# Token mixing of the next tile moved into the section before it, the first input issued first, and bonus sums by four quarter-array products

## What was changed

Mixing a section earlier, other setup, quarter products, other orders.

- The two mixing steps of TensorE and VectorE and the additions of GpSimd become steps of `norm` (letter L), so those of tile i+1 run in section i. VectorE writes its differences to two halves of the value tile of the tile's own parity instead of `tmp` and `vdf`.
- The bonus sum uses four 64 x 64 products, each on another quarter of the array, instead of two 128 x 128 products; VectorE writes the second half of `rk` with its two partition halves exchanged.
- The first input is issued before the constants. The memsets go from VectorE to GpSimd, the fill of `AM` from VectorE to ScalarE, and there are two setup semaphores instead of one.
- The orders of sections -1 and 0 get strings of their own (`FIRST`), and the other strings are new.

```diff
+ORDER = {"pe": ("FNNKOOFNNOKNOVNNNKNNVKRRRKBNNBVNNNNBBNBBNBNBNBBVBBEBNVBBNBBVBBBNBBNBXBBXBBNXBNBXBBXBBBLBBNXBXBXBBXBBN"
+            "LXXXLLX"),
+         "act": ("NFKFFFFFFDDVKNKNVKKRKEOOBRKBVKRXDXXBVBNNBNBBVVBXBBXBVBBBBBVBNBBLBBXBLLXBBBXBBXNXLX"),
+         "dve": ("OBOOBBBNBBBBBOBBOBBDBDBNDBBDKDDKKDKNEDDXEEBXBNXBXBXEXXXBEXBNXXBXXBLXBBXXXXBLXXBXNBXXXXXBXXXBLLXXXBBX"
+             "XLLLLLLLL"),
+         "pool": ("DBEXEFKXBBBBLLBBBBLLLLLLLL")}
+FIRST = {"pe": ("NNNNNFKNFVNNKNNNNNNNNNVKKRNNNNNNNNNNKVVVVRREXXXXXXLXXXNLLLXXX"),
+         "act": ("FKFFFFDDKFVFKKVKKREKKXXDRXVNNNNVRVVVLXNVNXXXXLNLXXLNX"),
+         "dve": ("NNNDDDDDDDKKDKKDXELXXEELXXXXXXXXXXXXNXXXEXXXXEXXXNXXXLLXXXXXLLLLLLXLNL"),
+         "pool": ("DFEXEKLLXLLLLLLLL")}
...
+        def part_of(par, n):
+
+            z = VU[par][:, 4 * (n % 2):4 * (n % 2) + 4, :].rearrange("p q c -> p (q c)")
+            return z.rearrange("p (h n) -> p h n", h=NH)
...
-                streams, order = {}, LAST if tn is None and tf is None else ORDER
+                streams, order = {}, LAST if tn is None and tf is None else FIRST if tb is None and to is None else ORDER
...
                 project(o[:, :], w1, xm).then_inc(*ring.fill((t, "mixin")))
                 yield "mixin"
-
-            def mixing(t):
                 pe.wait_ge(*mixh_ready(t))
                 four = [early_room(t, (t, "mix0", n), mixed(t, 2 * n + 1)) for n in range(4)]
...
                 yield "mix1"
+
+            def mixing(t):
                 o = early_room(t, (t, "lora"), lora_ready(t))
...
-                for h in range(NH):
-                    o = room((t, "rk", h), bonus_ready(t, h + 1))
-                    pe.matmul(o[:, :], bd, rk[:, h, :], start=True, stop=True).then_inc(*ring.fill((t, "rk", h)))
+                both = [room((t, "rk", h), bonus_ready(t, h + 1)) for h in range(NH)]
+                for p in (0, 64):
+                    for h, o in enumerate(both):
+                        p2 = 64 * h ^ p
+                        m = pe.matmul(o[p2:p2 + 64, :], bd[p:p + 64, p:p + 64], rk[p:p + 64, h, :], start=True, stop=True)
+                        if p:
+                            m.then_inc(*ring.fill((t, "rk", h)))
...
             act.dma_start(W[:, :], d["W"]).then_inc(s_w, 16)
+            for i in range(2):
+                act.activation(AM[i][:, :, :], am0.unsqueeze(1).to_broadcast([128, NP, 256]), ACT.Copy).then_inc(s_set, 1)
...
-            def mixing(t):
-                if t:
-                    dve.wait_ge(*ring.full((t - 1, "KT", NK - 1)))
+                if t == 0:
+                    dve.wait_ge(s_set, NSET)
+                    dve.wait_ge(s_clear, NCLEAR)
+                elif t >= 2:
+                    dve.wait_ge(*y_done(t - 2))
                 for k, (n, h) in enumerate(MIXED):
-                    _, _, maa, w = MIX[n]
+                    _, _, maa = MIX[n]
+                    w = part_of(par, n)
...
+                    if t and k == 4:
+                        pool.wait_ge(*ring.full((t - 1, "A", NK - 2)))
                     pool.wait_ge(*mixed(t, k + 1))
                     pool.tensor_tensor(columns(dst[:, h, :]), columns(w[:, h, :]), x_now_of(par, h), ALU.add).then_inc(*moved.up)
...
+            load_x(0)
             sp.dma_start(con[:, :], d["con"][:, 0:384]).then_inc(s_init, 16)
...
-            sp.wait_ge(s_set, NSET)
+            sp.wait_ge(s_clear, NCLEAR)
```

More of the change, by code:

```diff
@@ L51 @@
 CTOT = _at
[L53 to L61, removed]
+ORDER = {"pe": ("FNNKOOFNNOKNOVNNNKNNVKRRRKBNNBVNNNNBBNBBNBNBNBBVBBEBNVBBNBBVBBBNBBNBXBBXBBNXBNBBXBBXBBBLBBNXBXBBXBBN"
+            "LXXXLLX"),
[7 more added lines that the diff above has]
+         "pool": ("DFEXEKLLXLLLLLLLL")}
+LAST = {"pe": ("NOOONONNNNNNNNNBBNNNBBBBBNBBBBBNBBBBBNBBBBBNBBBNBBNBBBBBNBBBBBNBBBNBBNNNNN"),
+        "act": ("NONNOBBNBBBBBBBBNBBBBBBBBBNBBBBBBBBNN"),
+        "dve": ("BOOOBBBBBBBBBBBBBBBBONONNBBBBBBBBBBBNBBBBBNBN"),
         "pool": ("BBBBBBBBB")}
@@ L208, in program @@
         spare = Ring(spare_bank, [semaphore(f"spare_full{i}") for i in range(len(spare_bank))])
-        s_init, s_set, s_w, s_ffn, s_zero = (semaphore(n) for n in ("init", "set", "w", "ffn", "zero"))
+        s_init, s_set, s_clear, s_w, s_ffn, s_zero = (semaphore(n) for n in ("init", "set", "clear", "w", "ffn", "zero"))
         x_loaded, xT_ready, x0_ready = signal("x_loaded", B, 16), signal("xT_ready", NH), signal("x0_ready")
@@ L223, in program @@
             signal(n) for n in ("lora", "mixa_ready", "hk_ready", "gh_ready", "rn_ln", "rn_ready", "kk_ready"))
-        mkz_ready, em_ready, kem_ready, k_fin, b_fin, rk_ready = (signal(n) for n in ("mkz", "em_ready", "kem", "k_fin", "b_fin", "rk_ready"))
+        mkz_ready, em_ready, kem_ready, k_fin, b_fin = (signal(n) for n in ("mkz", "em_ready", "kem", "k_fin", "b_fin"))
+        rk_ready = signal("rk_ready", 3)
         dm_ready, e3_raw, qa_most, ek_ready, er_ready, es_ready, qa_ready, qr_ready, hat_ready = (
@@ L253, in program @@
                                                        hat[1][:, :, :, :].rearrange("p q x t -> p (q x t)"))]
-        NSET = 11
+        NSET, NCLEAR = 4, 7
         x_in, x_out = d["x"], d["out"]
@@ L281, in program @@
         c4 = cs[:, :, :].rearrange("p h (q j e) -> p (h q) j e", j=NJ, e=BL)
-        MIX = ((1, xwa, "maa_wa", tmp), (2, xk, "maa_k", vdf), (0, xrg, "maa_rg", tmp), (3, xv, "maa_v", vdf))
+        MIX = ((1, xwa, "maa_wa"), (2, xk, "maa_k"), (0, xrg, "maa_rg"), (3, xv, "maa_v"))
         MIXED = [(n, h) for n in range(4) for h in range(NH)]
@@ L657, in pe_program @@
             pe.wait_ge(s_set, NSET)
+            pe.wait_ge(s_clear, NCLEAR)
             run("pe", norm, mixing, decays, key, receptance, value, update, pairs, ffn, back, output, convert)
@@ L923, in act_program @@
             act.wait_ge(s_set, NSET)
+            act.wait_ge(s_clear, NCLEAR)
             run("act", norm, mixing, decays, key, receptance, value, update, pairs, ffn, back, output, convert)
@@ L971, in mixing @@
                     yield f"mix{n}{h}"
+            def mixing(t):
+                yield from ()
             def decays(t):
@@ L998, in key @@
                 dve.wait_ge(*k_ready(t))
-                dve.wait_ge(*moved(t, 6))
+                if t:
+                    dve.wait_ge(*ring.full((t - 1, "A", NK - 1)))
                 for h in range(NH):
@@ L1030, in update @@
                 dve.wait_ge(*kk_ready(t))
-                for h in range(NH):
-                    i = dve.scalar_tensor_tensor(out=rk[:, h, :], in0=rT[:, h, :], scalar=v("faaaa", h), in1=kT[:, h, :], op0=ALU.mult, op1=ALU.mult)
-                i.then_inc(*rk_ready.up)
+                dve.scalar_tensor_tensor(out=rk[:, 0, :], in0=rT[:, 0, :], scalar=v("faaaa", 0), in1=kT[:, 0, :], op0=ALU.mult, op1=ALU.mult).then_inc(*rk_ready.up)
+                for p in (0, 64):
+                    dve.scalar_tensor_tensor(out=rk[64 - p:128 - p, 1, :], in0=rT[p:p + 64, 1, :], scalar=v("faaaa", 1)[p:p + 64],
+                                             in1=kT[p:p + 64, 1, :], op0=ALU.mult, op1=ALU.mult).then_inc(*rk_ready.up)
                 yield "rk"
@@ L1215, in output @@
                     yield f"out{m2}"
[L1217 to L1223, removed]
             dve.wait_ge(s_init, 80)
@@ L1226, in dve_program @@
             dve.tensor_copy(ti[:, :], stage).then_inc(s_set, 1)
[L1227 to L1230, removed]
             run("dve", norm, mixing, decays, key, receptance, value, update, pairs, ffn, back, output, convert)
@@ L1252, in mixing @@
                     pool.wait_ge(*q_made(t - 1))
+                else:
+                    pool.wait_ge(s_set, NSET)
                 for k, (n, h) in enumerate(MIXED):
-                    _, dst, _, w = MIX[n]
+                    _, dst, _ = MIX[n]
+                    w = part_of(par, n)
+                    if t and k == 4:
+                        pool.wait_ge(*ring.full((t - 1, "A", NK - 2)))
                     pool.wait_ge(*mixed(t, k + 1))
@@ L1325, in output @@
                 yield from ()
-            pool.wait_ge(s_init, 80)
-            pool.wait_ge(s_set, NSET)
+            for level, col in ((1.0, 0), (-0.5, 1)):
+                pool.memset(one[:, col:col + 1], level).then_inc(s_clear, 1)
+            for z in (xT2[1][:, :, :, TT_:TT_ + 1], ST[:, :, :, :], TT[:, :, :], qpad[0][:, :, :, :, :, :], qpad[1][:, :, :, :, :, :]):
+                pool.memset(z, 0.0).then_inc(s_clear, 1)
+            pool.wait_ge(s_clear, NCLEAR)
             run("pool", norm, mixing, decays, key, receptance, value, update, pairs, ffn, back, output, convert)
@@ L1411, in sp_program @@
                     load_residual(to)
-                if tn is not None:
+                if tn:
                     load_x(tn)
```

## What the kernel has to compute

```python
xn = layernorm(x)
xx = shift(xn) - xn                                # the token before, minus this one
mix_in = tanh((xn + xx * maa_x) @ maa_w1)          # 4 groups of 32
mix = einsum('btfd,fdc->fbtc', mix_in, maa_w2)     # four 32 -> 256 products
xrg, xwa, xk, xv = (xn + xx * (maa_f + mix_f) for f in ...)
r = xrg @ wr;  k = xk @ wk;  v = xv @ wv;  g = tanh(xrg @ g1) @ g2
w, a, ma = low-rank products of xwa;  kk, mk = low-rank products of xk
y = wkv7(r, w, k', v, -kk, kk * a)                 # state recurrence over 4096 tokens
y = groupnorm(y) + sum_over_head(r * k' * faaaa) * v     # the bonus
s = (y * g) @ w_output
out = x + s * silu(ffn(xn))                        # FFN 256 -> 768 -> 256
```

## The kernel as it stood

| | before |
|---|---|
| median of 3 runs | 1711.84 us |
| the profiled execution's own time | 1702.38 us |
| its span | 1700.9 us |
| TensorE busy | 1563.8 us (92%) |
| VectorE busy | 1257.0 us (74%) |
| ScalarE busy | 1099.3 us (65%) |
| GpSimd busy | 536.9 us (32%) |
| share of TensorE in the chain that ended last | 75% |
| TensorE busy, 600 to 800 us | 191.86 of 200 us |
| TensorE busy, 0 to 160 us | 99.6 of 160 us |
| TensorE busy, 1600 to 1700.9 us | 82.3 of 100.9 us |

### One profiled run, no edit

One profiled execution on the slowest core, in us unless ns is written; L12 is line 12 of the kernel. 1 busy time (PEld: TensorE's weight loads), 2 busy tenths in 40 slices (PEclk: granted clock), 3 DMA queues, 4 the chain that ended last, 5 costly groups with the idle time before them and its releaser, 6 DMA issues.

```text
span 1700.9 us, 48139 instructions
## 1 busy us (share of the span) xinstructions
PE 1563.8 (92%) x20224; PEld 1076.6 (63%) x20224; DVE 1257.0 (74%) x2574; ACT 1099.3 (65%) x1937; POOL 536.9 (32%) x452
## 2 busy tenths in 40 slices
PE   2689999999999999999999999999999999999987
PEld 0255757668575766757567575766757576675765
DVE  3577887777787777787777778787778777777743
ACT  1748668485775849577584966848496684858612
POOL 0515233331514333142332424233252423315201
PEclk9879999999999999999999999999999999999999
DMA  4011021112102111120111112012110211211030
GB/s 141 0 30 20 19 42 31 31 33 43 32 15 46 30 31 32 34 42 15 36 40 31 32 25 50 16 31 45 32 32 22 39 30 31 42 35 32 5 59 26
DMA packets 251429, 57.83 MB, mean 34 GB/s; under 512 B 223696, under 2 KB 250704, under 8 KB 251088
## 3 DMA queue, kind: packets, MB, share of 16 engines
q1 hardware_dynamic: 241936, 41.95, 13.1%
q10 hardware_dynamic: 9280, 12.81, 2.2%
HBM read 36.38 MB, written 18.35 MB: 32 GB/s over the span
## 4 chain that ended last, share of the span: by engine, by line
PE 75%; DVE 8%; ACT 7%; POOL 4%; issue 3%; SPq 1%; DMA 1%; DVEq 0%; ACTq 0%; POOLq 0%
PE bank L521 19%; PE bank L531 9%; PE chunk L371 9%; PE bank L496 7%; POOL big L1256 4%; PE bank L651 3%; PE chunk L601 3%; PE chunk L629 3%; PE chunk L576 3%; PE bank L470 2%; PE bank L483 2%; PE bank L504 2%; PE bank L476 2%; PE chunk L585 2%; ACT Y L880 2%
## 5 line engine op out<-in xcount | busy, mean ns | idle before, releaser
L521 PE MATMUL bank<-xT,wg 128*128 128x256 f32 x768 | 199.7, 392 | 13.4 <-DVE KS L969 13.1
L521 PE MATMUL bank<-xT,wu 128*128 128x256 f32 x768 | 205.5, 393 | 0.7 <-ACT sg L854 0.7
L1315 POOL TENSOR_TENSOR SF<-ST,CT 128x256 f32<-128x256 f32 x128 | 81.9, 640 | 311.0 <-DVE ST L1175 310.8
L531 PE MATMUL bank<-wd,hT 128*128 128x256 f32 x768 | 176.8, 383 | 0.8 <-DVE hT L1135 0.8
L521 PEld LDWEIGHTS bank<-xT,wg 128*128 128x128 f32 x768 | 138.4, 190 | 46.4 <-DVE KS L969 25.6
L531 PEld LDWEIGHTS bank<-wd,hT 128*128 128x128 f32 x768 | 142.1, 190 | 20.3 <-DVE hT L1135 1.3
L521 PEld LDWEIGHTS bank<-xT,wu 128*128 128x128 f32 x768 | 134.1, 189 | 32.9 <-issue 12.2
L496 PE MATMUL bank<-qpad,KS 128*64 128x32 f32 x4096 | 140.6, 226 | 7.1 <-DVE KE L1107 4.9
L1256 POOL TENSOR_TENSOR big<-KS,xT 128x512 f32<-128x512 f32 x64 | 73.9, 1185 | 224.1 <-DVE KS L969 224.1
L371 PE MATMUL chunk<-KS,W 128*128 128x512 f32 x320 | 144.6, 598 | 0.0
L496 PEld LDWEIGHTS bank<-qpad,KS 128*64 128x64 f32 x4096 | 130.2, 140 | 16.6 <-issue 11.5
(11 more groups left out here) (160 smaller groups left out, 3545.4 us busy)
## 6 DMA issues: line engine op xcount, KB each, us to landing
smalls<-in_x SPq DMA_DIRECT2D x32, 256.0 KB, 3.0
Y<-in_x SPq DMA_DIRECT2D x32, 256.0 KB, 3.5
out<-fsil ACTq DMA_DIRECT2D x32, 256.0 KB, 2.5
scrA<-AM SPq DMA_DIRECT2D x64, 64.0 KB, 1.9
hat<-scrB SPq DMA_DIRECT2D x32, 128.0 KB, 3.4
hat<-scrF SPq DMA_DIRECT2D x32, 128.0 KB, 3.2
KE<-scrA SPq DMA_DIRECT2D x64, 32.0 KB, 2.3
scrT<-KE SPq DMA_DIRECT2D x16, 128.0 KB, 1.7
```

Source lines behind the costliest of these rows:

```text
L521: q = pe.matmul(o[:, TT_ * n2:TT_ * n2 + TT_], w[:, h, 128 * (n + n2):128 * (n + n2) + 128], x_now[:, h], start=(h == 0), stop=(h == NH - 1))
L531: q = pe.matmul(o[:, 256 * m:256 * m + 256], hT[:, n, 128 * m:128 * m + 128], wd[:, n, :], start=(n == 0), stop=(n == NF - 1))
L1315: pool.tensor_tensor(SF[:, :, :, :], ST[:, :, :, :], fade[:, c].unsqueeze(3).to_broadcast([128, B, NH, N]), ALU.mult).then_inc(*faded.up)
```

## Forecast, written ahead of the run

TensorE was taken to bound the steady part, while time saved in the first 30 us comes off one for one. The sum was 1712 - 17 (start) - 13 (bonus) - 20 (mixing) = 1662 us, range 1632 to 1692 us.

## Measured

Faster: a run takes 3.0% less time than it did.

| | before | after |
|---|---|---|
| median | 1708.71 us (4 runs) | 1654.11 us (4 runs, 1652.08 to 1671.89) |
| the profiled execution's own time | 1702.38 us | 1652.18 us |
| its span | 1700.9 us | 1650.7 us |
| TensorE busy | 1563.8 us | 1543.8 us |
| VectorE busy | 1257.0 us | 1157.5 us |

The ratio is 0.9703, with a 95% interval of 0.9629 to 0.9778. 1662 us, with a range of 1632 to 1692 us, had been predicted.

A forecast was written before the change was run, and what follows sets the result against it.

The forecast's parts named there:

- TensorE bounds the steady part: Steady part: TensorE busy about 191.8 us per 200 us window; a tile takes some 95.7 us, about 4 us idle.
- The first input issued first brings the first scaling 14 us forward, one for one: Start: input issued before the constants arrives at about 5 us; ScalarE's first scaling some 14 us earlier, saved one for one.
- Another 3 us from the order of the first sections: First sections: their order saves a few microseconds more, making 17 us together with the earlier first scaling.
- The quarter products give 0.82 us per tile, 13 us: Bonus sums: four quarter products take 1.09 us instead of 1.91, saving 0.82 us of TensorE per tile, 13 us over 16.
- Of 33 us of waits around the mixing 20 are saved, after a new wait of 0.8 us per tile: Mixing a section earlier: most of 33 us of waits goes; banks and GpSimd's addition cost about 0.8 us per tile; 20 kept.
- VectorE late with its pair work, 5 us at each border, 1757 us: Strongest way to slower: VectorE empties four banks late, TensorE stands some 5 us at 15 tile borders; 1757 us; slower 0.06.

## Afterwards

### Why the prediction came out near, and which steps of it failed

The main cause of the measured outcome is the shorter tile in the steady part, 97.27 us instead of 100.32, which is 33.2 us in the thirteen periods between the third tile and the sixteenth. It rests on the mixing moved over the section border together with the new orders. With both left as they were, and the new start and the quarter products put in, the kernel took 1697.5 us against 1706.7 before, and a tile 100.63 us. With them it took 1654.1. Of the 33.2 us, 13.4 went when the full bonus products were put back into the changed kernel, and 19.8 stayed. What the earlier mixing gives and what the orders give was not parted. A kernel with the new orders and the mixing moved back into its section took 1770.4 us, but TensorE waited 5.8 us per tile in it because its string had put a product of the feed-forward branch ahead of the low-rank products, whose bank VectorE emptied late. Counted from its first mixing step, VectorE emptied it no later there (13.4 us) than in the changed kernel (14.4 us), where that product comes behind them.

- *TensorE bounds the steady part.* It held, though the prediction gave a tile 95.7 us, which is near TensorE's busy time in one (96.3 us): the tile took 100.32 us, and TensorE was idle for 4.1 of them. Its share of the chain that ended last rose from 75% to 88%, and both its own work (17.5 us, of which 14.8 came back with the full bonus products) and its waits (15.7 us) were cut over thirteen periods.
- *The first input issued first brings the first scaling 14 us forward, one for one.* It held: the first TensorE product came 14.5 us earlier, and with the issue of the first input put back alone 12.0 us later again, with the stretch behind it unchanged at 161.7 us.
- *Another 3 us from the order of the first sections.* Too small: that stretch became 9.4 us shorter, 4 to 8 of it by the strings of its own, as a kernel with the steady sections' strings there shows (169.6 us for that stretch, against 161.7).
- *The quarter products give 0.82 us per tile, 13 us.* As a sum of its own this step failed. In the old orders they gave a tile nothing: it took 100.63 us, and the recurrence's next product waited for ScalarE (15.8 us in all instead of 6.9). In the new orders, with the full products put back, a tile was 1.16 us longer and the kernel took 1664.5 us instead of 1654.1. The size was nearly right; that it could be added without asking what stands behind those products was not.
- *Of 33 us of waits around the mixing 20 are saved, after a new wait of 0.8 us per tile.* This step failed, and the size of its gain came out by luck. The two old waits, of the low-rank products and of the gate product behind the mixing, did fall from 33.2 to 8.2 us. But the two new ones took 29.0 us, more than the 25.0 that went: 0.99 us at an ordinary border for GpSimd's addition and 0.86 us for a bank held by the mixing products. The prediction names both causes and prices them together at 0.8 us. What fell were waits that it didn't count: those before the transposes of the pair products behind ScalarE (9.3 us), before the norm products of the keys (8.5 us) and in the recurrence (6.9 us) shrank to 5.5 us together. TensorE's idle time in the thirteen periods fell by 15.7 us. With the new start and the quarter products alone they stayed (9.4, 8.6 and 15.8 us), so they went with the mixing and the orders. In the kernel with the new orders and the mixing back in its section 3.6 us of them were left, which points at the orders; but TensorE's wait of 5.8 us there also gives ScalarE time, so this is not shown.
- *VectorE late with its pair work, 5 us at each border, 1757 us.* That didn't happen in this kernel, where the wait for VectorE at the border was 0.86 us. The 1770 us of the kernel with the mixing moved back are near this number, but by another way, the bank of a feed-forward product.
- *What the prediction didn't have is the clock.* The new waits stand 0.66 us of work apart, and behind them TensorE's granted clock fell to 1.2 GHz in some tiles: in three of the thirteen steady ones of the changed kernel, and in 10 of 13 with the first input issued late, where such a tile is about 1.7 us longer (98.94 us against 97.27). These two waits are not the only ones: the kernel with the old mixing and orders, the new start and the quarter products had the same in six tiles, behind waits of 0.87 and 1.26 us, and the kernel before, with 0.88 and 1.26, in none of its steady tiles. What decides it stays open. The four runs of the changed kernel go with their mean clock: 1652.1 us at 0.982, 1652.2 at 0.981, 1656.0 at 0.978 and 1671.9 at 0.972. Most of the 6.9 us lost at the end goes with the clock too, since a kernel with the same strings there, and other ones in the first two sections alone, took 197.2 us from the sixteenth tile's transposes on at a clock of 0.98, and the changed kernel 202.4 at 0.95.

The Trainium skill, in the section "Terms" of its page "TensorE: Matmul & The Clock Gate", says that the cost of a throttled time is about that time multiplied by one minus the granted ratio, so half of it at the 1.2 GHz level. The trace agrees where TensorE is busy throughout: four products behind a border took 3.64 us instead of 1.94, 1.70 us more.

So the total of 1662 us was 8 us from the measured 1654 us with one error against another, and that is luck in part: the start and the first sections gave 23.9 us where 17 stood, the waits that fell were not those counted, the bonus was taken for independent, and the clock and the 6.9 us at the end were left out.

### What to carry to other kernels

A product made shorter in a hand-ordered kernel is worth its time only if what stands behind it on the same engine is ready: look at the next instruction's wait before adding the gain to a sum. When a step is moved over a section border, list what it holds there (banks, and the engine that empties them), and put work that needs none of it between the step and its first reader. List the same for that filling work: a gate product put there saved 0.31 us per tile, but in another order an up product ahead of the low-rank products, whose bank VectorE empties late, brought a wait of 5.8 us. A wait of a microsecond that comes back in each tile can cost twice, once itself and once in the clock behind it.

### What the runs showed of the hardware

The short steps of VectorE's triangular inverse, from the page of the kernel before and from the groups of lines of the kernel after (busy us, mean ns of one):

```profile
L1156 DVE SCALAR_TENSOR_TENSOR KE<-KE 128x15 f32<-128x15 f32 (+7 forms) x240 | 94.1, 392 | 9.7 <-DMA KE<-scrA 2.0
```

```profile
L1181 DVE SCALAR_TENSOR_TENSOR KE<-KE 128x15 f32<-128x15 f32 (+7 forms) x240 | 48.7, 203 | 13.1 <-DMA KE<-scrA 8.4
```

The same 240 instructions take half the time. Before, some of them ran beside GpSimd's additions for the mixing (L1256); VectorE's and GpSimd's timelines there show a step at 1.20 us while the additions run, and others of that chain, later and alone, at 0.22:

```profile
836.93 1.20 DVE L1160 SCALAR_TENSOR_TENSOR KE<-KE 128x55 f32<-128x55 f32 x1
838.17 0.22 DVE L1156 SCALAR_TENSOR_TENSOR KE<-KE 128x60 f32<-128x60 f32 x1
```

```profile
833.46 4.61 POOL L1256 TENSOR_TENSOR KS<-KS,xT 128x512 f32<-128x512 f32 x4
```

After the move the additions run beside other work (at one border until 886.9 us, and the chain begins at 888.9), some of them slower on their side (the later half at a mean of 1459 ns instead of 1185). VectorE's busy time fell by 83 us over the thirteen periods. The page "SBUF — State Buffer" of the Trainium skill says under "Who interferes with whom" that a VectorE instruction with two SBUF inputs contends with a GpSimd instruction that reads SBUF; these rows agree. How much of the 3 us per tile comes from it was not tried by itself.
